# Giving VectorE the fourth batch's row sums, re-ordering its last list, and counting the sums over values by even and odd batches

**Profile.** One profiled execution on the slowest core, in us unless ns is written; L12 is line 12 of the kernel. 1 busy time (PEld: TensorE's weight loads), 2 busy tenths in 40 slices (PEclk: granted clock), 3 DMA queues, 4 the chain that ended last, 5 costly groups with the idle time before them and its releaser, 6 DMA issues.

```text
span 528.5 us, 7401 instructions
## 1 busy us (share of the span) xinstructions
PE 449.6 (85%) x2258; PEld 364.9 (69%) x2258; DVE 437.4 (83%) x524; ACT 227.4 (43%) x545; POOL 279.6 (53%) x214
## 2 busy tenths in 40 slices
PE   1599987798988999999999979997899782939972
PEld 1488857785656888888888867885788561418852
DVE  5999469969960899869929997699969999998477
ACT  1145556633223645555565635453455340222131
POOL 2330004650440648887888788878887980650000
PEclk9999998999999999999999999998899895969997
DMA  8856616356355629944997399549945996898714
GB/s 302 287 220 190 179 40 227 113 149 170 109 171 195 174 82 256 265 124 127 267 237 204 111 249 264 167 128 260 275 123 143 247 250 258 214 375 325 241 57 143
DMA packets 44843, 104.61 MB, mean 198 GB/s; under 512 B 6849, under 2 KB 23490, under 8 KB 43782
## 3 DMA queue, kind: packets, MB, share of 16 engines
q1 hardware_dynamic: 38086, 86.56, 54.1%
q0 software_dynamic: 6720, 17.58, 12.0%
HBM read 35.95 MB, written 21.76 MB: 109 GB/s over the span
## 4 chain that ended last, share of the span: by engine, by line
PE 55%; DVE 16%; POOL 9%; DMA 7%; issue 7%; ACT 3%; SPq 2%; POOLq 0%; DVEq 0%
PE bank_d L1025 19%; PE bank_d L1034 11%; PE bank_d L1095 5%; POOL acc L597 4%; DMA xs<-normalised,reads 3%; PE bank_d L1023 3%; PE q_ps L1034 3%; POOL xs L567 2%; POOL routed L604 2%; DVE sco L891 2%; PE q_ps L1127 2%; PE bank_d L1030 2%; PE bank_d L1161 2%; DMA w_e<-shared 2%; PE bank_d L1178 2%
## 5 line engine op out<-in xcount | busy, mean ns | idle before, releaser
L1025 PE MATMUL bank_d<-w_e,tile_f 128*128 x560 | 145.3, 382 | 0.0
L597 POOL TENSOR_TENSOR acc<-acc,vslots 128x1024 f32<-128x1024 f32 x42 | 99.9, 2379 | 57.9 <-DVE vslots L951 56.8
L1025 PEld LDWEIGHTS bank_d<-w_e,tile_f 128*128 128x128 f32 x560 | 97.2, 192 | 8.4 <-issue 0.2
L567 POOL DMA_INDIRECT xs<-normalised,reads x70 | 78.9, 1127 | 38.9 <-ACT tile_f L682 16.7
L604 POOL DMA_INDIRECT routed<-ys,writes x70 | 73.9, 1055 | 20.6 <-issue 18.5
L951 DVE TENSOR_TENSOR vslots<-vslots,prb_ps 128x1024 f32<-128x1024 f32 x42 | 50.7, 1212 | 16.1 <-DMA vslots<-v 16.1
L886 DVE TENSOR_TENSOR kslot<-q_ps,kslot 128x1024 f32<-128x1024 f32 x48 | 58.4, 1217 | 2.4 <-DMA kslot<-rows 2.4
L891 DVE TENSOR_REDUCE sco<-kslot 128x64 f32<-128x1024 f32 x48 | 57.5, 1212 | 0.0
L1023 PE MATMUL bank_d<-brow,tile_row 128*128 128x256 f32 x140 | 53.5, 382 | 3.1 <-ACT tile_f L692 1.3
L700 ACT ACTIVATE ys<-bank_d,slot_w 128x256 f32<-128x256 f32 x70 | 33.2, 474 | 36.9 <-PE bank_d L1025 33.4
L583 POOL TENSOR_TENSOR vslots<-vslots,cst 128x560 f32<-128x560 f32 x8 | 14.9, 1866 | 54.1 <-DVE vslots L858 54.1
(11 more groups left out here) (173 smaller groups left out, 881.2 us busy)
## 6 DMA issues: line engine op xcount, KB each, us to landing
kslot<-rows SPq DMA_DIRECT2D x24, 448.0 KB
vslots<-v SPq DMA_DIRECT2D x21, 448.0 KB
rows<-in_x SPq DMA_DIRECT2D x16, 512.0 KB, 9.0
normalised<-rows SPq DMA_DIRECT2D x8, 512.0 KB, 3.2
w_e<-routed SPq DMA_DIRECT2D x4, 1024.0 KB, 9.0
kslot<-rows SPq DMA_DIRECT2D x8, 504.0 KB
kslot<-rows SPq DMA_DIRECT2D x8, 480.0 KB
w_e<-in_w SPq DMA_DIRECT2D x2, 1792.0 KB, 10.5
```

Source lines behind the costliest of these rows:

```text
L567: pool.indirect_dma_start(xs[:, m % XR, :], None, xn_dram, bass.IndirectOffsetOnAxis(ap=reads[:, m:m + 1], axis=0), bounds_check=NT * P - ...
L597: pool.tensor_tensor(dst, dst, src, ALU.add).then_inc(pv_added, 1)
L1025: mm = pe.matmul(o, left(c), right(c), start=False, stop=c == CH - 1)
```

**Timings so far.**

| | us |
|---|---|
| median of 3 runs | 532.89 (527.52 to 533.85) |
| profiled execution, its own time | 530.26 |
| its span | 528.5 |
| TensorE matmuls busy | 449.6 (85%) |
| VectorE busy | 437.4 (83%) |
| GpSimd busy | 279.6 (53%) |
| ScalarE busy | 227.4 (43%) |

**Computes.**

```python
xn = layernorm(x)
q, k, v = heads(xn @ W_qkv + b_qkv)                 # 16 heads of 16
attn = softmax(where(fenwick_mask, q @ k.T * 16 ** -0.5, -inf))
s = (attn @ v) @ W_proj + b_proj
shared = gelu(xn @ sw1 + sb1) @ sw2 + sb2
topv, topi = top_k(xn @ gate_w.T + expert_bias, 2)  # 7 experts
routed = sum(softmax(topv)[j] * expert[topi[j]](xn) for j in range(2))
out = x + s * silu(shared + routed)
```

**Change tried.** The fourth batch (number 3) has its two routed rows and its shared row added by VectorE, in two adds, and its SiLU taken over the whole batch, as for batches 4 to 7. In the last list the ninth and tenth product follow each other, the copies of the transposed sums (`mixl`) come right behind them, and the combinations and row sums come afterwards. The counter `pv_added` becomes two, one for even and one for odd batches; with it the first of a batch's sums waits for the batch two before instead of the batch just before.

```diff
-OWN = 4
+OWN = 3
...
-    out += product(5) + product(6) + [("gsum", 3, 0), ("gsum", 3, 1)] + product(7) + [("dsum", 4), ("silu", 4)]
-    out += product(8) + [("comb", 3), ("store", 3)] + product(9) + [("dsum", 5), ("silu", 5), ("comb", 4), ("store", 4)]
-    out += [("mixl", 0), ("mixl", 1), ("dsum", 6), ("silu", 6), ("proj", B - 1, 0), ("comb", 5), ("store", 5), ("dsum", 7), ("silu", 7)]
+    out += product(5) + product(6) + [("dsum", 3), ("silu", 3)] + product(7) + [("dsum", 4), ("silu", 4)]
+    out += product(8) + product(9) + [("mixl", 0), ("mixl", 1), ("comb", 3), ("store", 3), ("dsum", 5), ("silu", 5)]
+    out += [("proj", B - 1, 0), ("comb", 4), ("store", 4), ("dsum", 6), ("silu", 6), ("comb", 5), ("store", 5)]
+    out += [("dsum", 7), ("silu", 7)]
     return out + [("proj", B - 1, 1), ("comb", 6), ("store", 6), ("comb", 7), ("store", 7)]
...
-        pv_done, pv_added = sem("pv_done"), sem("pv_added")
+        pv_done, pv_added = sem("pv_done"), [sem("pv_added0"), sem("pv_added1")]
...
+        def sums(b, n):
+
+            return pv_added[b % 2], b // 2 * (ND - 1) + n
...
-                        sp.wait_ge(pv_added, m // NSH * (ND - 1) + m % NSH + WHOLE)
+                        sp.wait_ge(*sums(m // NSH, m % NSH + WHOLE))
...
-                    pool.wait_ge(pv_added, b * (ND - 1) + i - 1)
+                    pool.wait_ge(*sums(b, i - 1))
...
-                            if b * (ND - 1) + i > 1:
-                                dve.wait_ge(pv_added, (b - 1) * (ND - 1) + HALF if i == 1 else b * (ND - 1) + i - 1)
+                            if b or i > 1:
+                                dve.wait_ge(*(sums(b - 1, HALF) if i == 1 else sums(b, i - 1)))
...
-                        dve.wait_ge(pv_added, b * (ND - 1) + i - 1)
+                        if b >= 2 or i > 1:
+                            dve.wait_ge(*sums(b, i - 1))
                         to = flat(acc[b % 2][:])[:, lo // P * C:]
-                        dve.tensor_tensor(to, to, dst, ALU.add).then_inc(pv_added, 1)
+                        dve.tensor_tensor(to, to, dst, ALU.add).then_inc(pv_added[b % 2], 1)
```

More of the change, by code:

```diff
@@ L532, in _ @@
                     if GS <= b < 2 * GS:
+                        assert b - GS < OWN
                         drained(sp, ("gsum", b - GS, 0), ("gsum", b - GS, 1))
@@ L593, in _ @@
                     pool.wait_ge(pv_done, b * ND + i + 1)
-                    pool.wait_ge(pv_added, b * (ND - 1) + i - 1)
+                    pool.wait_ge(*sums(b, i - 1))
                     src = part[:, 0:TC - DIST[i] // P * C] if i < WHOLE else vslots[:, ring(i, b) % VS, :]
                     dst = flat(acc[b % 2][:])[:, lo // P * C:]
-                    pool.tensor_tensor(dst, dst, src, ALU.add).then_inc(pv_added, 1)
+                    pool.tensor_tensor(dst, dst, src, ALU.add).then_inc(pv_added[b % 2], 1)
                 if kind == "band":
@@ L918, in _ @@
                     if b:
-                        dve.wait_ge(pv_added, (b - 1) * (ND - 1) + 2)
+                        dve.wait_ge(*sums(b - 1, 2))
                     dve.tensor_tensor(prb_far[:], ex[:, :, NEAR:ND], inv.to_broadcast([P, TH, ND - NEAR]), ALU.mult)\
@@ L969, in _ @@
                     if i < VS:
-                        dve.wait_ge(pv_added, (B - 2) * (ND - 1) + WHOLE + 1 + i)
+                        dve.wait_ge(*sums(B - 2, WHOLE + 1 + i))
                     else:
@@ L1133, in _ @@
                     dst, fullsem = take(stage)
-                    pe.wait_ge(pv_added, (ND - 1) * (b + 1))
+                    pe.wait_ge(*sums(b, ND - 1))
                     for t in range(TT):
```

**Estimate beforehand.** The prediction took the end to be bound by VectorE. Gains of 7.7 us (tail) and 3.5 us (counter) sum to 11.2 us, from 532.89 us to 521.7 us, with a range of 515.5 to 527 us.

**Effect.** Change in run time: -2.9%.

The kernel after the change takes 515.69 us (median, 513.42 to 516.29), the kernel before in the same comparison 531.24 us (527.52 to 533.85). The ratio is 0.971, 95% interval 0.965 to 0.977: 2.9% faster. The profiled execution took 513.42 us with a span of 511.6 us, against 530.26 and 528.5 us.

A forecast was written before the change was run, and what follows sets the result against it.

The forecast's parts named there:

- The tail: Kernel's end: VectorE's 10.17 us wait for TensorE's fourth-batch sum goes, two adds of 1.22 us come; 7.7 us gained.
- TensorE doesn't become the limit: Kernel's end: TensorE's last transposes move some 5 us forward; the last projection is ready well before VectorE asks for it.
- The counter's gain: Split counter removes three VectorE waits for GpSimd, 14.2 us in total; at most 4.7 us come forward, 3.5 us counted.
- Where the counter's gain comes from: First two waits give nothing; the third, ending at 391.14 us on the chain that ended last, gives at most 4.7 us.
- VectorE ahead of GpSimd blocks the queue of shifts: Key shifts held behind value shifts; expert tiles end some 12 us later, about 537 us; chance 0.02 slower by over 2%.

**Why the prediction was right on the tail and wrong on the counter.**

The kernel got 2.9% faster, and the main cause is VectorE's 10.17 us wait near the end, which went because VectorE itself now adds the fourth batch's rows. With that part alone (new owner, new list, old counter) the kernel took 522.79 us against 529.84 us, ratio 0.986 (0.981 to 0.991). The second cause is the split counter: alone it gave 523.57 us against 529.41 us, ratio 0.989 (0.984 to 0.995).

**The tail: right.** The forecast took the end to be VectorE's work without a gap behind one wait, so that the wait of 10.17 us less two added instructions of 1.22 us would be gained, 7.7 us or a ratio of 0.986. With this part alone the ratio was 0.986, and VectorE works without idle time from its wait for the turned probabilities (TensorE transposes them) to its end. The time from the last batch's first products to that end fell from 54.0 us to 45.6 us, which is 8.4 us. That the whole execution came so near to the forecast is in part luck, as these products began 1.3 us later than before (473.23 against 471.91 us).

**TensorE doesn't become the limit: right.** After the change its last transposes end near 495.7 us and the last projection near 501 us, while VectorE reads the projection at 506.3 us. The order of the last list isn't what gained: with the fourth batch on VectorE and the order of before, the kernel took 514.37 us, ratio 0.970 (0.964 to 0.975), against 0.971 for the whole change.

**The counter's gain: right in sign, mis-sized.** It was put at 3.5 us out of at most 4.7 us, and is 5.8 us alone. The interval of that ratio (2.8 to 8.5 us) still holds the forecast, but in the trace VectorE begins the last batch's products 5.6 us earlier than before, only 0.1 us of it there by the first softmax. The sum of 11.2 us for the change became 14.2 to 15.5 us; 521.7 us had been forecast and 515.69 us was measured. That is 0.2 us inside the lower end of the stated range (515.5 us), and in a second comparison the same kernel took 515.17 us, so it is partly luck that the number lies in the range.

**Where the counter's gain comes from: wrong.** The forecast said that the first two of the three waits for GpSimd (those of batches 2 and 4) lie where TensorE and GpSimd set the pace and so give nothing, and that only the third (that of batch 5), on the chain that ended last, counts, up to its own 4.7 us. Both halves failed. With only the wait of batch 5 put back, VectorE stood still for 10.96 us and the kernel lost 1.8 us (516.93 against 515.17 us, hardly clear of noise), not the 4 to 6.5 us that the counter's whole gain would be. With the waits of batches 2, 3 and 4 put back instead, it lost 5.2 us (520.33 us). Nor was the chain behind the third wait VectorE's work alone: in the kernel before, 7.4 us of it, from 409.10 us on, are a transfer of shifted keys.

What the runs show in its place: between about 200 and 430 us GpSimd sets the pace, and a wait of VectorE costs the kernel by the hole (the idle time) that it makes in GpSimd's work. In that stretch of the kernel before, GpSimd waits more than 0.4 us for another engine only three times, always for VectorE's product, and TensorE's longest waits are for gathers that GpSimd issues:

```profile
POOL acc L597 <- DVE vslots L951: 3.8, 3, 1.3
PE bank_d L1161 <- DMA xs<-normalised,reads: 11.3, 4, 3.8
```

After the change the first of these rows is gone. Busy time doesn't show this: of these 230 us GpSimd is busy for 193.8 us, VectorE for 198.7 us and TensorE's matmuls for 214.9 us; the rest of GpSimd's time is mostly the 0.3 us between one of its gathers or scatters and the next. Two of the three holes (GpSimd's timeline, 340 to 450 us):

```profile
355.05 2.36 POOL L597 TENSOR_TENSOR acc<-acc,vslots 128x1024 f32<-128x1024 f32 x1 [1.27 <-DVE vslots L951]
...
406.17 2.35 POOL L597 TENSOR_TENSOR acc<-acc,vslots 128x1024 f32<-128x1024 f32 x1 [1.26 <-DVE vslots L951]
```

GpSimd finishes a batch's sums, that releases VectorE, and VectorE then needs a little more than GpSimd's next ten gathers and scatters to reach the first product that GpSimd adds. GpSimd takes its list in order, so the hole also moves all the gathers behind it, on which the expert tiles wait. After the change these rows have no idle time ahead of them, and GpSimd's last scatter begins at 426.92 us instead of 435.25 us:

```profile
349.07 2.38 POOL L603 TENSOR_TENSOR acc<-acc,vslots 128x1024 f32<-128x1024 f32 x1
...
398.23 2.38 POOL L603 TENSOR_TENSOR acc<-acc,vslots 128x1024 f32<-128x1024 f32 x1
```

With batch 2 waiting for batch 1, GpSimd's first sums of the two lie 51.2 us apart in each of three kernels; without the wait it is 49.5 to 49.6 us in each of five. From batch 1 to batch 5 it is 208.1 to 208.6 us with the single counter and 201.8 to 203.3 us with the two and no wait put back. With the two counters alone, GpSimd's first sum of batch 5 and VectorE's first products of the last batch both come 5.6 us earlier than before. So the forecast's own sentence that GpSimd sets the pace there was the clue that the waits matter, not that they don't.

GpSimd's delay isn't all of the loss. With the waits of batches 2 to 4 put back, the profiled execution took 5.4 us more: 3.1 us are GpSimd's delay by batch 5, 1.5 us came in before the last batch's products, where one wait for a shifted key is 2.17 instead of 0.74 us, and 0.8 us is a longer wait for the turned probabilities. Why these two grew isn't shown.

Only 1.24 to 1.27 us of such a step is seen as a hole. The remaining 0.4 us from batch 1 to 2 lies in GpSimd's gathers: the one behind batch 1's last sum took 1.81 us before and 1.31 us after. With the waits of batches 2 to 4 put back it took 1.04 us, but another, which begins 10.7 us later, took 1.72 us, where most take 1.03 us. Both times the last scatter ahead of batch 2's first sum begins 15.26 us behind the start of batch 1's last sum, and 14.84 us after the change. The Trainium skill, "Perfetto Trace Analysis", section "GPSIMD Engine Instruction", advises to time GpSimd's instructions by the spacing of their starts rather than by their spans. In this case the two agree: the next scatter starts 2.12, 1.62 and 1.34 us behind the starts of the gathers of 1.81, 1.31 and 1.04 us, always 0.3 us more than the span.

**VectorE ahead of GpSimd blocks the queue of shifts: hardly.** The strongest way to a slower kernel was that key shifts would stand behind value shifts. The waits for shifted values did grow, from 16.1 to 21.3 us, those for shifted keys in the same stretch only from 1.8 to 2.3 us, and in that stretch VectorE has that much time to spare beside GpSimd. Behind it, where VectorE works alone towards the end, one wait for a shifted key grew from 0.6 to 1.2 us.

**What to carry to other kernels.**

When an engine waits inside a loop with the engine that sets the pace, don't price the wait by its length: find the first instruction behind it that the pacing engine reads, and look for the idle time ahead of that one. Here 11 us of waiting cost 1.8 us. Three waits of 4.8 us cost 5.2 us; the trace puts 3.1 us of that on the delay of the engine that sets the pace. One counter for two ping-pong buffers makes each round wait for the round before; a counter for each buffer leaves only the true dependence. At an end where one engine works without a gap behind a single wait for another engine's queue, it can pay to give the waiting engine the work itself, even if it is the busier one there: two adds of 1.22 us bought off 10.17 us.

The Trainium skill, "Perfetto Trace Analysis", section "Optimization Strategy", says to look, in the stretch at hand, for the gaps on the engine that one optimizes for, and for the semaphore behind them. This case agrees once the engine is the right one: in the middle stretch the gaps that counted were GpSimd's 1.24 to 1.27 us, not VectorE's 4.7 us, though VectorE was busy for 198.7 of 230 us and GpSimd for 193.8 us.

**What was not expected of the hardware.**

In these traces GpSimd and VectorE hold each other up when both inputs of VectorE's instruction lie in SBUF, the large on-chip memory. Between 200 and 430 us of all eight traces, the softmax's subtraction, whose inputs `sco` and `red` both lie there, took 2.8 to 3.8 us in the 22 cases in which it ran beside a sum of GpSimd, and 0.82 to 0.83 us in the other 18. From the kernel before:

```profile
212.34 3.47 DVE L903 TENSOR_TENSOR ex<-sco,red 128x640 f32<-128x640 f32 x1
212.74 2.37 POOL L597 TENSOR_TENSOR acc<-acc,vslots 128x1024 f32<-128x1024 f32 x1
...
263.56 0.82 DVE L903 TENSOR_TENSOR ex<-sco,red 128x640 f32<-128x640 f32 x1
```

The key products, one of whose inputs is `q_ps` in PSUM, the memory that TensorE writes, took 1.21 to 1.23 us in 70 cases beside a sum of GpSimd, and the same in the 143 others.

It also goes the other way. Of 945 gathers and scatters in these stretches, 618 ran beside no VectorE instruction with both inputs in SBUF, and none of them took more than 1.04 us. Of the other 327, 124 took more than 1.2 us, up to 1.81 us. In the kernel before, the gather directly behind GpSimd's last sum of a batch took 1.81 us three times (233.86, 340.07 and 391.20 us), each time 0.05 to 0.06 us behind the start of VectorE's released add. With the wait of batch 5 put back the two again began together (add 386.24 us, gather 386.27 us), and there the gather took 1.04 us and the add 1.02 instead of 0.96 us. What decides which of the two gives way, and by how much, stays open.
